# A fused attention and mixture-of-experts block: joined q/k projection with transposing loads, pad scatters in place of cleared slots, experts and ending in one block, and first-group maxima between the links of the routing

## The chip, the cores and the metric

The kernel runs on one core of a Trainium2 chip. The metric is the time of one execution on the device in microseconds (us). Before the change it is 1049.03 us, the median of three runs (1048.06 to 1050.42).

## The reference

The input x is 4 sequences of 1024 tokens with 256 features (T = 4096 tokens, 32 tiles of 128 tokens). All parts start from x:

```python
xn = layernorm(x)
s = attention(xn, Wqkv, Wout)      # 16 heads of 16, causal, q and k rotated (RoPE)
# routed feed-forward on the same xn: 8 experts, hidden 512
probs = softmax(xn @ gate_w.T)
weights, index = top_k(probs, 2); weights /= weights.sum()
y_e = (silu(xn @ w1[e].T) * (xn @ w3[e].T)) @ w2[e].T
ffn = sum over the two chosen e of weights[e] * y_e
out = x + s * silu(ffn)
```

Everything is float32; the kernel splits what has to be precise into a high and a low float16 part and multiplies the parts.

## The kernel before, in words

The program has four blocks, each ended by a barrier of all engines. Each engine has a queue of its own, and works it off strictly in order; what is written in the functions `@block.vector`, `@block.scalar`, `@block.tensor`, `@block.gpsimd` and `@block.sync` is the order of VectorE, ScalarE, TensorE, POOL (GpSimd) and SP. SP only issues DMAs. The engines wait for each other through counting semaphores.

**`project` (lines 56 to 397).** SP loads the joint weight of q, k, v and the gate, then x in four quarters, then the constants (identity, masks, cosines and sines). VectorE takes the weight's maximum, POOL reduces it over the partitions (L205), VectorE makes the scaled halves `wqg_h` and `wqg_l` (L293, L296). A software pipeline over 32 tiles follows: eight steps written out, then a loop over four steps at a time, then six steps to run empty. For a tile:
- VectorE normalises it, `xn` (L325); ScalarE rounds it to the high half in `xhl` (L268); POOL subtracts for the low half (L220). `xhl` is kept: it is later scattered to the experts' slots.
- TensorE turns the halves (L370), ScalarE copies them to `xT` (L243), TensorE multiplies (L383, L384; 12 matmuls).
- ScalarE copies v (L249) and the gate's logits (L250). VectorE rotates q and k with two products, `by_cos` and `by_sin` (L339, L342), POOL adds them to `qk` (L216), ScalarE copies the high half into the slots of `qaug` and `kaug` (L264, L265), VectorE subtracts for the low half (L330, one each for q and k). Each head has four slots of 16: high and low halves, and a slot that later carries row maxima.
- TensorE turns q and k (L394, 16 turns), ScalarE copies the turned q (`qst`, L256), VectorE the turned k (`kst`, L348). SP stores v per tile, the turned q and k per pair of tiles, and a block of zeros every fourth step (L169), which clears the slots of `xg_d` in HBM.

**`attention` (519 to 1028).** 16 groups (4 sequences x 4 sets of 4 heads), three sets of buffers. SP loads kT, qz and vt of three groups at once (L608 to L610), later ones three groups ahead. A group has 40 units. A unit of *maxima*: TensorE multiplies q and k into one of six PSUM slots, VectorE takes the row maxima (L734). A unit of *scores*: TensorE multiplies k and q again, with the maxima subtracted through the fourth slot; ScalarE takes the exponential (L721); TensorE multiplies by v (L959). Beside each score unit runs a maximum unit 18 units ahead, so the first group's 40 units and 18 of the second stand by themselves at the start. When a group's 40 are taken, `join` and `copy_rows` (L741, L751, L753) and a small DMA put the maxima into qz.

VectorE first does the *routing* (L812 to L855, `route`): 43 small operations in a chain, each waiting for the one ahead (`link`), that find the two experts of each token, count tokens per expert with a matmul by TensorE and eight prefix sums, and give each token's slot, padded to blocks of 256 per expert (39 blocks). TensorE waits for the routing's slots before it starts the maxima. Then POOL scatters each of the 32 tiles twice into `xg_d` (L653), adds up the absolute weights that ScalarE has written (24 matrices, `size`: L697 with DMAs from ScalarE's queue; POOL's sums: L662), VectorE takes the maxima of the three sums in group 4 (L773) and computes scales at group 5, and POOL scales and splits the 24 matrices (L679 to L683). ScalarE's 24 `size` operations all stand before its first exponential.

**`experts` (1051 to 1216).** 39 blocks of 256 slots: a transposing DMA brings xgT (L1100), TensorE multiplies (L1199, L1213), ScalarE and VectorE gate, POOL scatters the result rows to `y_d` (L1120).

**`ending` (1219 to 1364).** 16 pairs of tiles. Per pair SP loads o and the two expert results from HBM (L1291 to L1293), TensorE turns o and multiplies by Wout (L1354, L1362), VectorE weighs the expert results (L1325, L1335), ScalarE takes the silu (L1315), VectorE multiplies and adds x (L1329, L1340), SP stores (L1298).

## Time and profile before

| what | value |
|---|---|
| median of three runs | 1049.03 us |
| the profiled execution's own time | 1045.74 us |
| its span | 1043.7 us |
| TensorE (PE) busy | 889.6 us, 85% |
| VectorE (DVE) busy | 718.2 us, 69% |
| ScalarE (ACT) busy | 661.7 us, 63% |
| POOL busy | 399.6 us, 38% |

The profile is of one execution. The share over the whole span says little here, since the four blocks have different bounds; times by stage say more. Positions are us from the span's start: the projection ends at about 174, attention at about 657, the experts at about 974 and 983, where the ending begins. In a timeline row stand the start, the duration, the engine and line, the operation with its output and inputs, and in brackets the engine's idle time before it and what ended it ("issue": nothing that the profile shows).

### The profile page before, as it was taken

Reading aid. Unit: us, or ns where it says so; the run is one execution under the profiler, and the core shown is the slowest. Engines: PE = TensorE matmul, PEld = TensorE weight load, DVE = VectorE, ACT = ScalarE, POOL = GpSimd, SP = SyncE. Lnnn points to the kernel's source line nnn. Section 1 sums busy time; section 2 is a strip of 40 time slices with the busy share of each in tenths; the row PEclk is TensorE's granted clock in tenths of the full one; section 3 lists DMA queues with packets and bytes.
Section 4 is the critical chain, followed back from the end, with each engine's and each line's share of the span. In section 5 each row is a group of like instructions: output and inputs, shape, how many; then the busy total and the mean of one; then the engine's idle time right before and its main releaser. Section 6 shows DMA issues by size and latency. Waiting matters only on the chain. (4 is left out here: it accounts for less than half of the span.)

```text
span 1043.7 us, 29314 instructions
## 1 busy us (share of the span) xinstructions
PE 889.6 (85%) x10314; PEld 580.5 (56%) x10315; DVE 718.2 (69%) x1417; ACT 661.7 (63%) x1153; POOL 399.6 (38%) x347
## 2 busy tenths in 40 slices
PE   0589992437999999999999998799999999999276
PEld 0356662212444444444444443588888888888264
DVE  5699995966999999999999960234334334434177
ACT  0388883348999889999999999244444444444132
POOL 1445441567697039999840000022222222222100
PEclk9999995557999999999999999899999999999699
DMA  9399997994422245555522200652222222222397
GB/s 252 100 260 281 288 283 235 362 334 141 135 75 73 69 128 159 167 156 158 155 78 73 73 13 12 136 144 66 71 65 65 71 65 65 71 65 56 108 317 249
DMA packets 197556, 148.02 MB, mean 142 GB/s; under 512 B 84512, under 2 KB 173088, under 8 KB 197472
## 3 DMA queue, kind: packets, MB, share of 16 engines
q1 hardware_dynamic: 178624, 103.01, 36.9%
q0 software_dynamic: 10272, 31.24, 9.0%
q10 hardware_dynamic: 8576, 12.58, 3.6%
q8 instruction: 61, 1.00, 0.4%
q14 instruction: 23, 0.19, 0.1%
HBM read 73.59 MB, written 62.73 MB: 131 GB/s over the span
## 5 line engine op out<-in xcount | busy, mean ns | idle before, releaser
L721 ACT ACTIVATE probs<-psum,scales 128x512 f32<-128x512 f32 (+2 forms) x640 | 368.3, 664 | 31.9 <-PE psum L925 14.6
L734 DVE TENSOR_REDUCE row_max<-psum 128x1 f32<-128x512 f32 (+3 forms) x640 | 364.2, 631 | 27.8 <-PE psum L906 21.3
L921 PE MATMUL psum<-qz,kT 64*128 64x512 f16 (+3 forms) x768 | 216.3, 331 | 25.6 <-ACT probs L721 21.9
L902 PE MATMUL psum<-kT,qz 64*128 64x512 f16 (+3 forms) x768 | 219.0, 347 | 17.9 <-DVE row_max L734 9.2
L1199 PE MATMUL psum<-xgT,w_all 128*128 128x256 f16 x1872 | 213.0, 275 | 7.6 <-DMA xgT<-xg_d 7.6
L1120 POOL DMA_INDIRECT y_d<-ysb,row_of x78 | 74.9, 960 | 365.3 <-issue 201.8
L1199 PEld LDWEIGHTS psum<-xgT,w_all 128*128 x1872 | 184.2, 98 | 30.3 <-issue 7.9
L959 PE MATMUL psum<-probs,vt 128*32 128x256 f32 (+1 forms) x2560 | 190.5, 370 | 1.1 <-ACT probs L721 1.1
L921 PEld LDWEIGHTS psum<-qz,kT 64*128 64x128 f16 x768 | 68.7, 93 | 158.9 <-ACT probs L721 104.9
L1168 DVE SCALAR_TENSOR_TENSOR hf<-psum,escale,sil 128x512 f32<-128x512 f32 x78 | 58.6, 751 | 129.0 <-ACT sil L1136 126.7
L1136 ACT ACTIVATE sil<-psum,escale 128x512 f32<-128x512 f32 x78 | 53.6, 687 | 91.4 <-PE psum L1199 91.3
L1213 PE MATMUL psum<-w_all,hh 128*128 x624 | 108.6, 273 | 0.4 <-DVE hl L1170 0.4
L904 PE MATMUL psum<-masks 64*128 64x128 bf16 x512 | 101.0, 227 | 0.0
L923 PE MATMUL psum<-masks 64*128 64x128 bf16 x512 | 100.2, 217 | 0.0
L1142 ACT ACTIVATE hh<-hf 128x512 f16<-128x512 f32 x78 | 49.1, 629 | 73.6 <-DVE hf L1168 73.6
L1170 DVE TENSOR_TENSOR hl<-hf,hh 128x512 f16<-128x512 f32 x78 | 54.0, 693 | 55.6 <-ACT hh L1142 55.6
L906 PE MATMUL psum<-masks 64*128 64x64 bf16 x512 | 91.5, 197 | 0.0
L925 PE MATMUL psum<-masks 64*128 64x64 bf16 x512 | 91.1, 190 | 0.0
L1213 PE MATMUL psum<-w_all,hl 128*128 x312 | 85.1, 273 | 0.0
L902 PEld LDWEIGHTS psum<-kT,qz 64*128 64x128 f16 x768 | 69.3, 95 | 25.5 <-DVE row_max L734 15.9
L959 PEld LDWEIGHTS psum<-probs,vt 128*32 128x32 f32 x2560 | 50.6, 108 | 50.8 <-issue 18.3
L653 POOL DMA_INDIRECT xg_d<-w_all,slot_of x64 | 62.2, 972 | 34.1 <-issue 18.9
(156 smaller groups left out, 1421.5 us busy)
## 6 DMA issues: line engine op xcount, KB each, us to landing
xg_d<-zeros SPq DMA_DIRECT2D x8, 1285.0 KB, 10.2
v_d<-vaug SPq DMA_DIRECT2D x32, 256.0 KB, 4.6
qT_d<-qst SPq DMA_DIRECT2D x16, 512.0 KB, 4.0
kT_d<-kst SPq DMA_DIRECT2D x16, 512.0 KB, 4.7
kT<-kT_d SPq DMA_DIRECT2D x16, 512.0 KB, 4.5
qz<-qT_d SPq DMA_DIRECT2D x16, 512.0 KB, 6.0
vt<-v_d SPq DMA_DIRECT2D x16, 512.0 KB, 8.2
w_all<-y_d SPq DMA_DIRECT2D x32, 256.0 KB, 4.7
```

The costliest lines, as they stand in the source:

```text
L721: act.activation(to, unit_view(SLOT["S", g, k], heads, hi - lo), ACT.Exp, scale=score_scale).then_inc(s_taken, 1)
L734: dve.tensor_reduce(row_max[:, 1 - c, place(heads[0]):place(heads[-1]) + 1, i], view, AX, ALU.max).then_inc(m_taken, 1)
L902: m = pe.matmul(ps[:, n * w:end], qz[b][r, h // 2, i * P:(i + 1) * P], kT[b][r, h // 2, k0:k0 + w], start=True, stop=not masked)
L904: m = pe.matmul(ps[:, end - P:end], masks[r, 0], masks[r, 2], start=False, stop=False)
L906: m = pe.matmul(ps[:, end - P // 2:end], masks[r, 1], masks[r, 3, P // 2:P], start=False, stop=True)
L921: m = pe.matmul(ps[:, at:at + w], kT[b][r, h // 2, j * P:(j + 1) * P], qz[b][r, h // 2, lo:hi], start=True, stop=not masked)
L923: m = pe.matmul(ps[:, at:at + P], masks[r, 1], masks[r, 5], start=False, stop=False)
L925: m = pe.matmul(ps[:, at:at + P // 2], masks[r, 0], masks[r, 4, 0:P // 2], start=False, stop=True)
L959: m = pe.matmul(pv[c][32 * h:32 * h + 32, lo:hi], vt[g % 3][:, j, h, :], probs[(NV * g + part) % PROBS][:, h, lo:hi], start=first, stop=(j ...
L1120: pool.indirect_dma_start(out=y_d, out_offset=bass.IndirectOffsetOnAxis(ap=row_of[:, u, r:r + 1], axis=0), in_=ysb[:, u, r], in_offset=Non ...
L1199: m = pe.matmul(ps[:, c % 2 * B2:(c % 2 + 1) * B2], w_all[:, e, part, at:at + P], xgT[:, b, xo + k, :], start=k_ == 0, stop=k_ == 5)
L1213: m = pe.matmul(ps_y[u][:, r], hx[:, u, c, r * P:(r + 1) * P], w_all[:, e, part, 2048 + c * D:2048 + (c + 1) * D], start=k_ == 0, stop=k_ ...
```

## The change

It changes all four blocks; the arithmetic of attention's groups and of the experts stays.

1. *Projection.* All 37 steps are written out, without a loop. ScalarE centres x (`xc`) and makes the high half with the scale; VectorE makes the low half in one operation; POOL has only the preparations left. q and k go into one buffer `aug` with a pitch that lets one operation serve both. Nothing is turned: SP stores `aug` as it is (`qk_d`, 4 KB per token), and v without padding (17 columns per head instead of 32). No zeros are stored. The first tiles' statistics come ahead of the weights; the cosines and sines ahead of x's later quarters.
2. *Loads of the groups* turn while they load (`dma_start_transpose`). `vt` has heads 17 columns apart; a head's matmul takes 32 columns from there, so it reads into the next head's, whose results are not used.
3. *Routing.* Each link is followed by one unit of `first_rows`: the first group's 40 maxima, join, copy, then those of the second group. One prefix sum over a segmented row replaces eight. Six links find the 1792 unused slots, and POOL scatters zeros there (14 DMAs). TensorE no longer waits for the routing before the maxima.
4. *Weight sizes.* ScalarE sizes 4 matrices, then the exponential for the gates, then 12 more, and the last 8 within groups 0 to 3. The scales are taken at group 7 instead of 5.
5. *Experts and ending* are one block. x, o and Wout are loaded during the first experts; the pairs' y is loaded as soon as the last scatter has landed, eight pairs deep. ScalarE weighs the first expert result, VectorE adds the second; TensorE runs up to six pairs ahead.

```diff
 # project, gpsimd (in `step`)
-                    pool.tensor_tensor(qk[:, v], by_cos[:, b], by_sin[:, b], ALU.add).then_inc(s["qk_done"], 1)
...
-                    pool.tensor_tensor(xhl[:, n.times(1), D:2 * D], xn[:, u % 2], xhl[:, n.times(1), 0:D], ALU.subtract).then_inc(s["lo_done"], 1)
-            pipeline(pool, step)
 # project, scalar
+            def centred(n):
+                act.wait_ge(s["centre"], 1 if n < FIRST else 2)
+                if n >= 2:
+                    act.wait_ge(s["lo_done"], n - 1)
+                act.activation(xc[:, n % 2], xall[:, n], ACT.Identity, bias=centre[:, n:n + 1]).then_inc(s["xc_done"], 1)
...
+                    act.activation(xhl[:, n.at, 0:D], xc[:, u % 2], ACT.Copy, scale=rstd[:, 0, n.at:n.at + 1]).then_inc(s["hi_done"], 1)
+                if n.at + 1 < NT:
+                    centred(n.at + 1)
...
-                    act.activation(qst[:, c, :, h:h + P], ps_tq[:].bitcast(F16).rearrange("p (h t) -> p h t", h=8), ACT.Copy).then_inc(s["q_evac"], 1)
...
+                    act.activation(slots(v, 0, 0), both, ACT.Copy).then_inc(s["qk_hi"], 1)
+                    act.activation(slots(v, 1, 2), both, ACT.Copy).then_inc(s["qk_hi"], 1)
 # attention, sync
-                sp.dma_start(kT[g % 3][:], kT_d[pair:pair + 2, :, cols].rearrange("r p t -> p r t")).then_inc(load[g % 3], 16)
-                sp.dma_start(qz[g % 3][:], qT_d[pair:pair + 2, :, cols].rearrange("r p t -> p r t")).then_inc(load[g % 3], 16)
+                sp.dma_start_transpose(kT[g % 3][:], qk_d[rows_of, H * 64 + at * 64:H * 64 + (at + GH) * 64]).then_inc(load[g % 3], 16)
+                sp.dma_start_transpose(qz[g % 3][:], qk_d[rows_of, at * 64:(at + GH) * 64]).then_inc(load[g % 3], 16)
 # attention, gpsimd
+            pool.wait_ge(routed, PADDED)
+            pool.wait_ge(zero_set, 1)
+            for n in range(PADS):
+                pool.indirect_dma_start(out=xg_d, out_offset=bass.IndirectOffsetOnAxis(ap=pad_slot[:, n:n + 1], axis=0),
+                                        in_=zeros[:], in_offset=None).then_inc(zero_out, 16)
 # attention, scalar
-            for m in range(3 * E):
+            for m in range(EARLY):
+                if m == SIZED_FIRST:
+                    act.wait_ge(routed, EXP_AT)
+                    act.activation(per_token[:, 5], per_token[:, 4], ACT.Exp, scale=logit_scale[:]).then_inc(exped, 1)
+                size(m)
...
+                    if k in LATE_AT and EARLY + 2 * g + LATE_AT.index(k) < 3 * E:
+                        size(EARLY + 2 * g + LATE_AT.index(k))
 # attention, vector
+            def first_rows():
+                n = taken[0]
+                taken[0] += 1
+                if n < NU:
+                    maxima(0, n)
+                elif n == NU:
+                    join(0)
+                elif n == NU + 1:
+                    copy_rows(0)
+                elif n < NU + 2 + LEAD:
+                    maxima(1, n - NU - 2)
...
                     ins.then_inc(routed, 1)
+                    first_rows()
                     dve.wait_ge(routed, count[0])
 # experts and ending, sync
+            sp.wait_ge(y_out[0], 32 * ((NBLK + 1) // 2))
+            sp.wait_ge(y_out[1], 32 * (NBLK // 2))
+            for n in range(PAIRS + Y_RING + 2):
+                t = n - Y_RING - 2
+                if n < PAIRS:
+                    if n >= Y_RING:
+                        sp.wait_ge(f2_done, 2 * (n - Y_RING) + 2)
+                    sp.dma_start(y[:, n % Y_RING, 0], rows(y_d, 1 + 2 * P * n)).then_inc(y_in[n % Y_RING], 16)
...
 # constants: EARLY = 16, SIZED_FIRST = 4, LATE_AT = (12, 32), RANKS_AT = 18, PADS = 14
-SCALES_AT = 5
+SCALES_AT = 7
```

Where the change moves instructions, three places show it. The first is VectorE in one step of the projection, before (inside the loop; `kst` is the turned k, rows without an output are register work):

```order
L325 TENSOR_SCALAR xn<-w_all,mv,rstd 128x256
L328 REGISTER_ALU
L330 TENSOR_TENSOR qaug<-qk,qaug 128x16x16 [waits qk_hi]
L330 TENSOR_TENSOR kaug<-qk,kaug 128x16x16
L339 ISA [waits qk_done,qkv_done]
L339 TENSOR_TENSOR by_cos<-psum,cos_sb 128x512
L342 REGISTER_ALU
L342 TENSOR_TENSOR by_sin<-psum,sin_sb 128x512
L348 COPY kst<-psum 128x8x128 [waits k_out1,aug_done]
```

and in the change (`w_all` is here the memory of `xhl`):

```order
L316 TENSOR_TENSOR by_cos<-psum,cos_sb 128x512 [waits qk_done,qkv_done]
L319 TENSOR_TENSOR by_sin<-psum,sin_sb 128x512
L323 SCALAR_TENSOR_TENSOR w_all<-xc,rstd,w_all 128x256 [waits hi_done]
L329 TENSOR_TENSOR qk<-by_cos,by_sin 128x512 [waits qk_lo,rope_done]
L334 TENSOR_TENSOR aug<-qk,aug 128x2x16x16 [waits qk_hi]
```

The normalising and the copy of the turned k are gone, the addition of POOL has come in, and two subtractions have become one.

The second is VectorE at the start of attention, before (`row_max` are the maxima; the routing's last link is L855):

```order
L858 TENSOR_SCALAR scales<-pow 128x1
L860 TENSOR_SCALAR scales<-scales,pow 128x1 [waits at_scaled]
L861 TENSOR_SCALAR scales<-pow 128x1
L812 TENSOR_REDUCE per_token<-logits 128x32 [waits at_ones_set]
L813 TENSOR_TENSOR osb<-logits,per_token 128x256 [waits at_routed]
L814 TENSOR_TENSOR osb<-osb,small_sb 128x256 [waits at_routed]
...
L855 CAST expert_of<-per_block 128x39 [waits at_routed]
L734 TENSOR_REDUCE row_max<-psum 128x2 [waits at_m_ready,at_routed]
```

and in the change:

```order
L889 TENSOR_SCALAR scales<-pow 128x1
L891 TENSOR_SCALAR scales<-scales,pow 128x1 [waits at_scaled]
L892 TENSOR_SCALAR scales<-pow 128x1
L830 TENSOR_REDUCE per_token<-logits 128x32 [waits at_ones_set]
L736 TENSOR_REDUCE row_max<-psum 128x2 [waits at_m_ready]
L831 TENSOR_TENSOR osb<-logits,per_token 128x256 [waits at_routed]
L736 TENSOR_REDUCE row_max<-psum 128x2 [waits at_m_ready]
L832 TENSOR_TENSOR osb<-osb,small_sb 128x256 [waits at_routed]
```

The second link now stands behind the first maximum, which waits for TensorE (`at_m_ready`).

The third is TensorE there, before (L978 and L979 count the tokens):

```order
L978 MATMUL psum<-both,rank_w 128x256 [waits at_routed,at_ones_set]
L979 MATMUL psum<-both,rank_w 128x256
L902 MATMUL psum<-kT,qz 128x128 [waits at_zeroed,at_load0,at_routed]
L902 MATMUL psum<-kT,qz 128x128
L904 MATMUL psum<-masks 128x128 x2
```

and in the change, its first rows and, after 18 units, the counting:

```order
L929 MATMUL psum<-kT,qz 128x128 [waits at_zeroed,at_load0,at_ones_set]
L929 MATMUL psum<-kT,qz 128x128
L931 MATMUL psum<-masks 128x128 x2
...
L1008 MATMUL psum<-both,rank_w 128x256 [waits at_routed]
L1009 MATMUL psum<-both,rank_w 128x256
L929 MATMUL psum<-kT,qz 128x512 [waits at_m_taken]
```

The maxima no longer wait for the routing, but for the first load alone; the counting has moved behind 18 of them.

## Rows read from the trace of the kernel before

**Rows 1.** Stages: length, busy of PE, PEld, DVE, ACT, POOL; PEclk, DMA share, GB/s

```profile
34.00:168.00 134.00, 117.45 (x1024) 79.30 (x1024) 126.69 (x235) 104.56 (x223) 63.27 (x65) 0.97 0.91 249
174.00:191.00 17.00, 2.16 (x18) 0.80 (x18) 14.80 (x48) 5.72 (x6) 1.93 (x5) 0.50 0.94 320
191.00:226.00 35.00, 20.54 (x179) 9.83 (x179) 33.82 (x65) 12.88 (x13) 26.47 (x29) 0.50 1.03 347
226.00:241.00 15.00, 0.00 (x0) 0.00 (x0) 0.00 (x0) 8.23 (x9) 8.48 (x10) 0.50 0.91 299
661.00:971.00 310.00, 309.11 (x2808) 275.52 (x2806) 121.86 (x234) 128.85 (x195) 72.94 (x76) 0.99 0.31 78
994.00:1044.00 50.00, 34.49 (x177) 27.11 (x174) 38.49 (x87) 16.24 (x29) 0.00 (x0) 0.97 0.86 278
```

**Rows 2.** Timeline of the start: last weight operation on VectorE, first subtraction on POOL

```profile
15.88 1.97 DVE L296 SCALAR_TENSOR_TENSOR wqg_l<-wqg_f,rscale,wqg_h 128x1536 f16<-128x1536 f32 x2
...
33.38 1.26 POOL L220 TENSOR_TENSOR w_all<-xn,w_all 128x256 f16<-128x256 f32 x2 [7.65 <-issue]
```

**Rows 3.** Timeline of VectorE in the steady projection

```profile
132.41 0.68 DVE L339 TENSOR_TENSOR by_cos<-psum,cos_sb 128x512 f32<-128x512 f32 x1
133.01 0.67 DVE L342 TENSOR_TENSOR by_sin<-psum,sin_sb 128x512 f32<-128x512 f32 x1
...
134.20 1.06 DVE L325 TENSOR_SCALAR xn<-w_all,mv,rstd 128x256 f32 x1
135.18 0.85 DVE L330 TENSOR_TENSOR qaug<-qk,qaug 128x256 f16<-128x256 f32 x1
135.96 0.41 DVE L330 TENSOR_TENSOR kaug<-qk,kaug 128x256 f16<-128x256 f32 x1
```

**Rows 4.** Groups by line, ScalarE: busy us, mean ns, idle before and what ended it

```profile
L256 ACT ACTIVATE qst<-psum 128x1024 f16<-128x1024 f16 x32 | 32.8, 1025 | 17.7 <-PE psum L394 17.7
L697 ACT ACTIVATE w_all<-stage 128x1024 bf16<-128x1024 f32 x24 | 25.3, 1056 | 34.9 <-DMA stage<-in_w1t 15.4 <-DMA stage<-in_w2t 11.5 <-DMA stage<-in_w3t 8.0
L268 ACT ACTIVATE w_all<-xn 128x256 f32 (+1 forms) x32 | 13.1, 409 | 2.7 <-DVE xn L325 2.7
```

**Rows 5.** Border of attention: page's DMA issues (us to landing), then timeline of SP and PE

```profile
kT_d<-kst SPq DMA_DIRECT2D x16, 512.0 KB, 4.7
...
174.13 0.38 SPq L608 DMA_DIRECT2D kT<-kT_d  x1
...
241.64 0.61 PE L921 MATMUL psum<-qz,kT 64*128 64x512 f16 x1 [16.86 <-ACT probs L721]
```

**Rows 6.** A transposing load: issue, and the DMA queue from 694 to 696.5 (packets, MB)

```profile
657.39 1.37 SPq L1100 DMA_TRANSPOSE xgT<-xg_d  x1
...
q1 hardware_dynamic: 1328, 0.26, 57.5%
```

**Rows 7.** Stores of the 16 groups: duration min/median/max in ns, first and last start

```profile
L621 SPq DMA_DIRECT2D o_d<-osb x16: 372/415/461, 285.0 to 654.0; - x16
```

**Rows 8.** Timeline of POOL's last scatter and first sum, and VectorE's first weight maximum

```profile
274.57 0.97 POOL L653 DMA_INDIRECT xg_d<-w_all,slot_of  x1 [0.30 <-issue]
...
282.79 2.13 POOL L662 TENSOR_TENSOR w_all<-w_all 128x1024 f32<-128x1024 f32 x1 [0.15 <-POOL w_all L658]
...
345.74 1.22 DVE L773 TENSOR_REDUCE amax_k<-w_all 128x1 f32<-128x1024 f32 x1
```

**Rows 9.** Timeline around the ending (POOL, SP, DVE), and its DMA queue from 976 to 1044

```profile
973.31 0.96 POOL L1120 DMA_INDIRECT y_d<-ysb,row_of  x1 [0.30 <-issue]
...
982.79 0.38 SPq L1274 DMA_DIRECT2D wo<-in_woutt  x1
...
1036.36 0.68 DVE L1329 TENSOR_TENSOR r<-psum,sg 128x512 f32<-128x512 f32 x1
1036.95 0.87 DVE L1335 SCALAR_TENSOR_TENSOR f<-w_all,gates,f 128x256 f32<-128x256 f32 x2
...
q1 hardware_dynamic: 17680, 17.04, 78.4%
```

More of the change, by code:

```diff
@@ L118, in pipeline @@
         def pipeline(eng, step):
[L119 to L124 removed]
+            for n in range(NT + REST):
                 step(Count(None, n), n % 4)
@@ L385, in step @@
                     m.then_inc(s["qkv_done"], 1)
-                t, b = n - REST, (u - REST) % 2
-                if live(t):
-                    pe.wait_ge(s["qk_lo"], t.times(2, 2))
-                    after(pe, s["q_evac"], t.times(1))
-                    after(pe, s["k_evac"], t.times(1))
-                    for aug, ps in ((qaug, ps_tq), (kaug, ps_tk)):
-                        for c in range(8):
-                            m = pe.matmul(ps[:].bitcast(F16)[:, c * P:(c + 1) * P], aug[:, b, 2 * c:2 * c + 2].rearrange("p h e d -> p (h e d)"), ident[:],
-                                          is_transpose=True, start=True, stop=True)
-                    m.then_inc(s["aug_done"], 1)
             pipeline(pe, step)
@@ L508 @@
 SLOTS = NBLK * SLOT_BLOCK
+PADS = (SLOTS - 2 * T) // P
 WCOLS = 3 * 1024
@@ L512, with attention @@
 EXP_AT = 14
+RANKS_AT = 18
 SCALES = 8
-SCALES_AT = 5
+SCALES_AT = 7
+EARLY = 16
+SIZED_FIRST = 4
+LATE_AT = (12, 32)
 STAGE_ROWS = (2, 2, 4)
-ROUTED = 14 + 3 + 1 + 8 + 1 + 6 + 2 + 6
-def attention(nc, psum, qT_d, kT_d, v_d, o_d, ident, ident_f, masks, pow2, w_all, xg_d, wts, escale, xhl, logits, rank_f, small, gates,
+ROUTED = 14 + 3 + 1 + 2 + 1 + 6 + 2 + 6
+PADDED = ROUTED + 6
+def attention(nc, psum, qk_d, v_d, o_d, ident, ident_f, masks, pow2, w_all, xg_d, wts, escale, xhl, logits, rank_f, small, gates,
               slot_of, expert_of, xhl_id):
@@ L862, in _ @@
             route()
-            for p in range(NU):
-                maxima(0, p)
-            join(0)
-            copy_rows(0)
-            for p in range(LEAD):
-                maxima(1, p)
+            while taken[0] < NU + 2 + LEAD:
+                first_rows()
             for g in range(GROUPS):
@@ L938, in slot_free, with maxima_ahead @@
                         pe.wait_ge(rows_copied, g + 1)
-            def maxima_ahead(g, first):
-                for p in range(0, first, 2):
+            def maxima_ahead(g, a, z):
+                for p in range(a, z, 2):
                     for m in (p, p + 1):
@@ L1031, in halves, with experts_and_ending @@
         return n if self.loop is None else self.loop * k + n
-def experts(nc, psum, w_all, escale, expert_of, ident, xg_d, y_d, spare_rows, x, xs, late_in):
+PAIRS = NT // 2
+Y_RING, S_RING, OUT_RING = 8, 6, 4
+AHEAD = 5
+def experts_and_ending(nc, psum, w_all, escale, expert_of, xg_d, y_d, spare_rows, x, o_d, woutt, out, ident_f, gates):
     with ExitStack() as ctx:
@@ new lines, in turn, with product @@
+            def turn(n):
+                if n >= 2:
+                    pe.wait_ge(oT_done, n - 1)
+                for j in range(2):
+                    for c in range(2):
+                        at = (2 * j + c) * P
+                        m = pe.transpose(ps_t[n % 2][:, at:at + P], os_[:, 2 * n + j, c * P:(c + 1) * P], ident_f[:])
+                m.then_inc(o_turned, 1)
+            def product(n):
+                pe.wait_ge(oT_done, n + 1)
+                if n >= S_RING:
+                    pe.wait_ge(r1_done, n - S_RING + 1)
+                elif n >= 4:
+                    pe.wait_ge(y_done, NBLK)
+                for j in range(2):
+                    for c in range(2):
+                        m = pe.matmul(ps_s[n % S_RING][:, j * D:(j + 1) * D], oT[:, n % 2, (2 * j + c) * P:(2 * j + c + 1) * P], wo[:, c, :], start=c == 0, stop=c == 1)
+                m.then_inc(s_done, 1)
@@ L1368, in moe_attention_kernel @@
+            pe.wait_ge(o_in, 64)
+            pe.wait_ge(wo_in, 16)
+            for n in range(PAIRS):
+                turn(n)
+                if n >= 1:
+                    product(n - 1)
+            product(PAIRS - 1)
 def moe_attention_kernel(nc, x, wqkvg, w1t, w3t, w2t, woutt, rope_cos, rope_sin, ident16, ident32, mask_values, ranks_f, small, token_ids, spare_rows, out):
```

498 lines of the change are left out of this document (223 added, 275 removed).

## The prediction

> **What bounds the kernel now.** I read the busy times by stage first [rows 1]; the reader is to see there which engine fills each stretch, because each has a bound of its own. From 34 to 168 us (the projection) VectorE is busy 126.69 of 134 us and TensorE 117.45. From 174 to 226 us VectorE works almost without a gap, 14.80 of 17 us on the routing and 33.82 of 35 on the first maxima. From 226 to 241 us VectorE and TensorE are idle while ScalarE is busy 8.23 of 15 us. From 661 to 971 us TensorE is busy 309.11 of 310: the experts, which the change leaves alone. The ending (994 to 1044) is the only stretch where no engine is near full and the DMA share is 0.86. The clock of TensorE is at its lower level of 1.2 GHz (0.50) from 174 to 241 us, while it has little to do.
>
> I then read the timeline at each border. At the start, the weights are ready at 15.88 + 1.97 = 17.85 us, but tile 0's low half is made by POOL, whose first subtraction starts at 33.38 us after 7.65 us of idle time that nothing in the profile explains; TensorE's first instruction waits for it [rows 2]. In the steady projection VectorE issues seven operations per tile, one behind the other [rows 3]: by_cos 0.60 us (132.41 to 133.01), by_sin and kst 1.19 together (133.01 to 134.20), xn 0.98, qaug 0.78, then kaug (0.41 long; operations follow about 0.07 before the one ahead has ended, so 0.34): 3.9 us. Five of the seven rows stand there, one of each kind but kst. Thus 32 tiles take 125 us, and VectorE alone sets that.
>
> **The change, part by part.** The profiled execution took 1045.74 us around its span of 1043.7; the median of the three runs is 1049.03. I work out differences and take them off the median.
>
> *Projection.* From VectorE go xn (0.98), kst (half of the 1.19) and the two halves' subtractions (0.78 + 0.34); it gets the low half of x (one 256-wide two-input operation: 0.34, as kaug), the qk addition that was POOL's and one joint 512-wide subtraction (0.60 each: the by_cos spacing is the nearest 512-wide row). Per tile 0.60 + 0.60 + 0.34 + 0.60 + 0.60 = 2.74, say 2.8 us. POOL has nothing left in the loop. TensorE loses 16 transposes per tile. ScalarE's 104.56 us of the stage lose the copy of 1.025 us (32.8) and gain one centring copy per tile, 32 x 0.409 = 13.1 [rows 4]: 84.9, or 2.65 us per tile, just below VectorE. So I keep VectorE as the bound.
>
> Start: statistics, the root and the inversion now stand ahead of the weights in VectorE's queue, but they fill the wait for the all-reduce, so the weights end at about 18.5 instead of 17.85. The first low half follows directly: no POOL, and the masks are no longer waited for. From 18.5 VectorE has 32 x 2.8 = 90 us, the other tiles' statistics (6 x 1.4), aggregates (1.9) and inversion (1.0), some 101 in all; about 4 for the first product to arrive and for the x quarters that are now queued behind the cosines; 2 for the last tile's halves; 4.7 for the last store to land (today's kT store [rows 5], same size); under 1 for the barrier. The projection ends at about 129 instead of 174.1, where today's attention issues its first load [rows 5]. Gain 45 us. Ends: 3.3 us per tile gives 16 us less (29), 2.6 gives 6 more (51).
>
> *Routing and first maxima.* Today: some 16.4 us of links, 34.6 of 58 maxima, then TensorE waits 16.86 us for a ScalarE that still sizes weights [rows 5]: the first exponential comes 66.8 us after the attention's start. In the new order the second link stands behind the first maximum, which needs the first load. That load is now two transposing DMAs and one plain. What the trace has of this kind is the experts' xgT, half the size: issuing takes 1.37 us, and 0.26 MB in 2.5 us keeps the DMA engines 57.5% busy [rows 6], about 1.4 us of full use. So between 2 x 1.4 + 2 = 5 us and, with issue doubled twice, v behind and the weights' 1.5 MB beside it, 15; I take 10, since the first three weight fetches compete. Then VectorE needs 15 for the links (seven scans fewer, seven small links more, the gaps between links now filled) and 34.6 for the maxima: 10 + 49 = about 59. ScalarE now sizes 16 of 24 matrices first; at today's pace (25.3 us busy and 34.9 of waiting for 24 [rows 4], 2.5 each) that is 40 us, plus a wait for the exponential's input in the middle; it is hidden under the 59, and would cost directly if it were late. Gain 66.8 - 59 = 8 us; ends 0 and 15. TensorE has time for both clocks there: it waits for VectorE in any case.
>
> *Groups.* ScalarE takes eight sizings (1.056 us [rows 4], plus a DMA issue and a drain) in the first four groups, two in each. A group takes (654.0 - 285.0) / 15 = 24.6 us [rows 7], with ScalarE over 90% busy and TensorE nearer full. Some 3.3 us more per group against 2 of slack: loss 5 us, ends 0 and 13. The group loads become transposes, two per group, hidden unless they pass 12 us each.
>
> *POOL's chain.* Scattering starts 26 us later after the attention's start: the load's 10 us and 35 maxima of 0.60 stand before it, less 5 of links. 14 pad scatters of 0.97 + 0.30 us are added (18 us). The delay of the scales by two groups (49 us) covers this: today the sums end at 282.79 + 24 x 2.1 = 333, and VectorE wants them at 345.74 [rows 8], a margin of 12. New: -26 - 18 + 49 - 8 + 5 = 14 with the order as planned, less 8 if POOL again sits idle before its first addition as at 33.38. Cost zero; what covers it is that margin of 6 to 14 us.
>
> *Ending.* Today the last y scatter is issued at 973.31 and lands about 3 us later; the barrier and the first load put 982.79 between [rows 9], and the ending then moves 17.04 MB at 78.4% of the DMA engines. In the change the 4 MB of o and the weights come in during the experts, TensorE goes on without a pause, and 12.6 MB are left from 977. At the stage's 278 GB/s that is 45 us; with the engines full, 17.04 MB in 0.784 x 68 us, 39. VectorE's rows give 0.59 + 0.87 + 0.68 = 2.1 us per pair (the last addition is as long as the product) with f1 moved to ScalarE, ScalarE and TensorE about the same, so 2.3 to 2.5 per pair, 16 x 2.4 = 38. First y at 980, 38 for the pairs, 4 for the last chain and 3 for the last store: 1025 instead of 1043.7. Gain 19; ends 14 (DMA sets it) and 24.
>
> Sum: 45 + 8 - 5 + 19 = 67. 1049 - 67 = **982 us**.
>
> **Rivals.** (1) *ScalarE or the stores pace the projection.* For it: 2.65 against 2.8 is close, and the 249 GB/s of the stage shows that DMA matters; against it: a tile now writes 0.65 MB instead of 1.09 (no zeros, narrower v). At 3.3 us per tile 16 us are lost: 998 us. The Trainium skill, "ScalarE: Activation LUTs", section "What ACT_TABLE_LOAD costs", says that each per-partition pointer operand adds about 93 ns to an activation; the centring and the scaled copy would have one each, and by it ScalarE would need 2.65 + 0.19 = 2.84 us and become the bound by a little. The rows here have no pair that differs in that alone. I give this 15%.
>
> (2) *POOL is late.* If scattering and sums take 20 us longer than worked out, VectorE waits in group 6 behind its first weight maximum, with all later maxima queued behind it, and TensorE behind those. The loss is the excess over the margin, about 10 us: 992 us. 8%.
>
> (3) *Slower: the transposing loads bound the groups.* Two per group, from rows of 512 bytes that lie 4 KB apart, a pattern that no row shows. It decides when two take longer than a group plus the gain divided over 16 groups, 24.6 + 67/16 = 28.8, so at 14.4 us for one. At 20 us each the groups would take 40 and the kernel 1049 - 67 + 16 x 15.4 = 1228 us. Against it: xgT, half the size, is through the engines in 2.5 us [rows 6], so the double would be in 5, a third of that. 3%.
>
> (4) *Everything at the good ends*: 51 + 12 - 2 + 22 = 83, so 966, or below if the tiles run at 2.6. 8%.
>
> That the change does less than it says could only be in the routing: if the first load came at 15 us, the interleaving would gain nothing there; that is in the ends above.
>
> **How the numbers follow.** The forecast has 66%, its own range 968 to 996. The range reaches to (1), (2) and (4) and somewhat beyond their centres: 958 to 1004. Outside lie (3), (1) with the ending at its end as well, and (4) with 2.5 us per tile: less than 2 in 10. A measurement of this kernel can tell about 0.2%, 2 us, from no change. Only (3) is slower: 0.03; between, 0.01; faster 0.96.
>
> **What would show it.** Right: VectorE's by_cos spacing in the projection at 2.7 to 2.9 us without idle time, TensorE's first matmul near 20 us, the attention's first load near 129; the first exponential 55 to 62 us behind that, with VectorE stalled some 9 us once, at its first maximum; o_d stores 24.6 us apart from the fifth group on and 1 to 2 us more before; the first y load within 1 us of the last scatter's landing, and some 47 us from there to the end. Wrong: idle time of VectorE for ScalarE at each tile (rival 1), for POOL in group 6 (rival 2), or of TensorE for the transposed loads at each group's start (rival 3).

## The result and the profile after

The changed kernel takes 1005.59 us, the median of four runs (1003.85 to 1008.33); the kernel before took 1049.72 on the same chip. The ratio is 0.9575, 95% interval 0.9536 to 0.9615. The profiled execution took 1007.03 us around a span of 1005.0. The kernel is faster by 44 us, where 67 were forecast, and lies above the forecast's range of 968 to 996. The two traces are 38.7 us apart (1043.7 and 1005.0). One execution of all that follow, the longest of the five without interleaving (1048.80 us), had a lower mean granted clock (0.922, the others 0.927 to 0.930) and is left out of that run's median; that run's only trace is of it, so its waits are read for their kind alone. Both traces, cut at the same events:

| stretch (us) | before | forecast | after |
|---|---|---|---|
| start to the attention's first load | 174.1 | 129 | 128.8 |
| to the first exponential of the scores | 66.8 | 59 | 65.0 |
| to the experts' first matmul | 419.9 | 425 | 444.7 |
| to the issue of the last result scatter | 312.5 | 312.5 | 318.4 |
| to the end of the span | 70.4 | 51 | 48.1 |

The projection came out as forecast and the ending better; the forecast was lost in between. By stage (columns as in [rows 1]):

```profile
34.00:118.00 84.00, 68.81 (x444) 39.71 (x444) 81.83 (x173) 75.68 (x192) 0.00 (x0) 0.96 0.58 214
129.00:152.00 23.00, 0.51 (x13) 0.55 (x15) 0.69 (x3) 5.51 (x5) 1.58 (x8) 0.50 1.13 209
152.00:194.00 42.00, 20.74 (x179) 9.39 (x173) 41.55 (x104) 13.10 (x14) 11.45 (x12) 0.50 0.94 253
194.00:638.00 444.00, 411.79 (x6105) 184.96 (x6105) 369.84 (x705) 387.44 (x681) 257.94 (x190) 0.97 0.43 106
639.00:951.00 312.00, 306.95 (x2783) 272.16 (x2781) 121.63 (x234) 126.44 (x194) 71.16 (x74) 0.99 0.36 91
959.00:1005.00 46.00, 30.67 (x167) 26.53 (x165) 32.57 (x64) 29.53 (x61) 0.00 (x0) 0.88 0.82 274
```

VectorE fills the projection (81.83 of 84) and the maxima (41.55 of 42). Between them lie 23 us in which TensorE and VectorE do next to nothing (0.51 and 0.69 us) and the DMA share is above 1. VectorE in the steady projection, which answers to [rows 3]:

```profile
61.20 0.69 DVE L316 TENSOR_TENSOR by_cos<-psum,cos_sb 128x512 f32<-128x512 f32 x1
61.80 0.69 DVE L319 TENSOR_TENSOR by_sin<-psum,sin_sb 128x512 f32<-128x512 f32 x1
62.39 0.49 DVE L323 SCALAR_TENSOR_TENSOR w_all<-xc,rstd,w_all 128x256 f16<-128x256 f32 x1
62.79 0.70 DVE L329 TENSOR_TENSOR qk<-by_cos,by_sin 128x512 f32<-128x512 f32 x1
63.39 0.70 DVE L334 TENSOR_TENSOR aug<-qk,aug 128x512 f16<-128x512 f32 x1
63.99 0.70 DVE L316 TENSOR_TENSOR by_cos<-psum,cos_sb 128x512 f32<-128x512 f32 x1
```

Five operations and no idle time: 63.99 - 61.20 = 2.79 us per tile. The border to the attention, which answers to [rows 5] (timelines of SP, VectorE and ScalarE):

```profile
128.81 3.82 SPq L594 DMA_TRANSPOSE kT<-qk_d  x1
132.68 7.38 SPq L595 DMA_TRANSPOSE qz<-qk_d  x1
140.11 0.58 SPq L596 DMA_DIRECT2D vt<-v_d  x1
140.74 9.87 SPq L594 DMA_TRANSPOSE kT<-qk_d  x1
...
152.21 0.43 DVE L736 TENSOR_REDUCE row_max<-psum 128x2 f32<-128x256 f32 x1 [22.15 <-PE psum L933]
...
193.80 0.69 ACT L723 ACTIVATE probs<-psum,scales 128x512 f32<-128x512 f32 x1 [9.06 <-PE psum L952]
```

VectorE waits 22.15 us at its first maximum, with the whole routing queued behind it. What the loads took from issue to landing, in 128 to 152 us, 257 to 273 us and 452 to 468 us (DMA issues of each window):

```profile
kT<-qk_d SPq DMA_TRANSPOSE x2, 16.5
...
vt<-v_d SPq DMA_DIRECT2D x1, 272.0 KB, 9.6
...
kT<-qk_d SPq DMA_TRANSPOSE x1, 6.4
qz<-qk_d SPq DMA_TRANSPOSE x1, 8.8
...
kT<-qk_d SPq DMA_TRANSPOSE x1, 4.3
```

With little beside it a transposing load lands in 4.3 us; beside POOL's scatters and one weight fetch in 6.4 and 8.8; at the start, among seven weight fetches of 512 KB and the other groups' loads, in 16.5 (group 1's kT, issued at 140.74; the view gives no time for the other). The issue takes long too: SP's queue is held 3.82 and 7.38 us by the first two transposes, so vt goes out 11.3 us behind kT; a plain load held it 0.38 us before [rows 5]. In the groups this shows as waits of TensorE that the kernel before does not have (timeline of PE), and the clock falls behind them (windows of the 6 and 8 us that follow; the clock is the number after the five engines):

```profile
239.34 0.21 PE L948 MATMUL psum<-qz,kT 64*128 64x128 f16 x1 [4.17 <-DMA vt<-v_d]
272.09 0.26 PE L948 MATMUL psum<-qz,kT 64*128 64x128 f16 x1 [3.99 <-DMA vt<-v_d]
408.96 0.21 PE L948 MATMUL psum<-qz,kT 64*128 64x128 f16 x1 [1.84 <-DMA vt<-v_d]
```

```profile
239.00:245.00 6.00, 5.66 (x65) 2.02 (x65) 3.06 (x7) 3.12 (x6) 4.59 (x5) 0.72 0.31 111
272.00:280.00 8.00, 7.91 (x87) 2.98 (x89) 4.74 (x10) 4.31 (x8) 6.11 (x7) 0.67 0.31 107
```

The first store of o comes 52.6 us after the first exponential (44.1 before), the second 33.1 later (25.6 before); later the period is mostly 25.6 us as it was. In the stretch in which VectorE takes the weights' maxima and group 6 waits for its load, three periods are 27.5, 29.8 and 27.4 (27.5, 27.8 and 25.7 before). In the experts, VectorE's row numbers wait for a scatter, and TensorE for VectorE (two timelines; then DMA issues of 690 to 700 us and of 740 to 760 us):

```profile
698.36 0.16 DVE L1274 SCALAR_TENSOR_TENSOR dump<-row_in,spare 128x2 f32<-128x2 int32 x1 [5.02 <-DMA y_d<-ysb,row_of]
...
699.52 2.79 PE L1320 MATMUL psum<-xgT,w_all 128*128 128x256 f16 x24 [1.65 <-DVE hf L1265]
```

```profile
y_d<-ysb,row_of POOLq DMA_INDIRECT x2, 5.5
...
y_d<-ysb,row_of POOLq DMA_INDIRECT x6, 2.4
```

While 1 MB of o is loaded beside it a scatter lands in 5.5 us, otherwise in 2.4. The ending, which answers to [rows 9] (POOL, SP, VectorE):

```profile
956.88 0.96 POOL L1194 DMA_INDIRECT y_d<-ysb,row_of  x1 [0.30 <-issue]
...
959.28 0.37 SPq L1175 DMA_DIRECT2D w_all<-y_d  x1
...
979.99 0.69 DVE L1301 TENSOR_TENSOR w_all<-w_all,xs 128x512 f32<-128x512 f32 x1 [3.74 <-DMA out<-w_all]
...
987.03 0.69 DVE L1294 TENSOR_TENSOR w_all<-psum,w_all 128x512 f32<-128x512 f32 x1
...
989.07 0.68 DVE L1294 TENSOR_TENSOR w_all<-psum,w_all 128x512 f32<-128x512 f32 x1
```

The first y load follows the last scatter by 2.4 us (the ending's first load by 9.5 before), and a pair takes 2.04; one wait of 3.74 us for an earlier store of `out` lies in between.

### The profile page after: what moved, and what is told of

The parts are those of the page before. It is cut to its first block and busy times, and to the rows that moved or that the text cites. A ratio compares the mean times of both kernels' runs of the same rounds, so it can differ in the third digit from the quotient of the medians.

```text
span 1005.0 us, 27010 instructions
## 1 busy us (share of the span) xinstructions
PE 859.0 (85%) x9802; PEld 546.4 (54%) x9803; DVE 677.2 (67%) x1355; ACT 656.4 (65%) x1185; POOL 350.1 (35%) x310
## 5 line engine op out<-in xcount | busy, mean ns | idle before, releaser
L736 DVE TENSOR_REDUCE row_max<-psum 128x1 f32<-128x512 f32 (+3 forms) x640 | 369.2, 632 | 52.4 <-PE psum L933 42.5
L929 PE MATMUL psum<-kT,qz 64*128 64x512 f16 (+3 forms) x768 | 222.0, 348 | 50.4 <-DMA vt<-v_d 33.6
L948 PE MATMUL psum<-qz,kT 64*128 64x512 f16 (+3 forms) x768 | 220.0, 334 | 22.6 <-DMA vt<-v_d 10.7
L986 PE MATMUL psum<-probs,vt 128*32 128x256 f32 (+1 forms) x2560 | 195.1, 378 | 1.1 <-ACT probs L723 1.1
```

What stands on the lines that cost most here:

```text
L736: dve.tensor_reduce(row_max[:, 1 - c, place(heads[0]):place(heads[-1]) + 1, i], view, AX, ALU.max).then_inc(m_taken, 1)
L929: m = pe.matmul(ps[:, n * w:end], qz[b][r, h // 2, i * P:(i + 1) * P], kT[b][r, h // 2, k0:k0 + w], start=True, stop=not masked)
L948: m = pe.matmul(ps[:, at:at + w], kT[b][r, h // 2, j * P:(j + 1) * P], qz[b][r, h // 2, lo:hi], start=True, stop=not masked)
L986: m = pe.matmul(pv[c][32 * h:32 * h + 32, lo:hi], vt[g % 3][:, j, h * VCOLS:h * VCOLS + 32], probs[(NV * g + part) % PROBS][:, h, lo:hi], ...
```

## The experiments

Each kernel is the changed one with the edit shown. The kernel before took 1051 to 1053 us (medians) beside them and 1049.72 beside the changed one, so a difference of up to some 4 us between two runs says nothing by itself.

**Is the first load slow by itself, or through the weights?**

```diff
 # attention, scalar
+            act.wait_ge(load[0], 48)
             for m in range(3):
                 fetch(m)
```

> ScalarE issues its first weight fetch only when group 0's load has landed; all else as in the changed kernel. Theory (the load is slow because 3 MB of weights share the DMA engines with it; undisturbed one transposing load lands in 4.3 us): first maximum at 138 to 141 us instead of 152.2, first exponential at 181 to 184, 992 to 996 us. Rival (a transposing load from rows 4 KB apart is slow by itself, issue of 4 to 10 us): first maximum at 147 or later, sizing ends later, 1004 to 1012 us.

Measured: 995.80 us (991.13 to 998.84). Timelines of SP, VectorE and ScalarE:

```profile
128.47 1.91 SPq L594 DMA_TRANSPOSE kT<-qk_d  x1
...
138.16 0.43 DVE L737 TENSOR_REDUCE row_max<-psum 128x2 f32<-128x256 f32 x1 [8.42 <-PE psum L934]
...
185.30 0.69 ACT L724 ACTIVATE probs<-psum,scales 128x512 f32<-128x512 f32 x1 [2.78 <-PE psum L953]
```

The wait falls from 22.15 to 8.42 us and the first maximum stands 9.7 us behind the first issue, so the weight fetches made the load late. The time is inside the theory's range. The first exponential gains 8.5 us, not the 10 to 13 expected: the routing now waits 5.55 us for the gates' exponential, which stands behind four sizings.

**What is the interleaving worth?** It is taken back alone (the gates' exponential then comes after one sizing, so that the links do not wait for four):

```diff
-RANKS_AT = 18
+RANKS_AT = 0
-SIZED_FIRST = 4
+SIZED_FIRST = 1
 # attention, vector, in link
                     ins.then_inc(routed, 1)
-                    first_rows()
                     dve.wait_ge(routed, count[0])
 # attention, tensor
-            pe.wait_ge(load[0], 48)
             pe.wait_ge(zeroed, 4)
-            maxima_ahead(0, 0, RANKS_AT)
...
+            pe.wait_ge(load[0], 48)
             maxima_ahead(0, RANKS_AT, NU)
```

> The interleaving alone is taken back: all links of the routing stand ahead of the first maximum again, and the count of tokens ahead of the wait for the first load; the exponential for the gates comes after 1 sizing instead of 4, since the routing would otherwise stand 12 us for it. Theory (the first transposing load, not VectorE, sets the start: VectorE stands 22.15 us for it, and the links would lie in that wait): routing over by 150 us, first maximum still near 152, first exponential at 183 to 187 instead of 193.8, 996 to 999 us in all. Rival (the maxima fill the gaps between links, as the change means it): the first exponential comes 5 to 10 us later than now, 1010 to 1015 us.

Measured: 1034.29 us, the median of four (1032.17 to 1036.76; with the fifth, 1048.80, it is 1035.85), 29 us slower than the changed kernel: neither value. Timelines of POOL, SP and PE, and the landing of group 1's kT in 150 to 180 us:

```profile
143.74 1.31 POOL L644 DMA_INDIRECT xg_d<-w_all,slot_of  x1 [13.06 <-DVE per_expert L873]
...
141.06 21.14 SPq L594 DMA_TRANSPOSE kT<-qk_d  x1
...
202.32 0.29 PE L928 MATMUL psum<-kT,qz 64*128 64x128 f16 x2 [22.24 <-DMA vt<-v_d]
230.82 0.58 PE L947 MATMUL psum<-qz,kT 64*128 64x512 f16 x1 [20.42 <-DMA qz<-max_rows]
```

```profile
kT<-qk_d SPq DMA_TRANSPOSE x1, 35.5
```

The routing is over at 146.5 us as expected, and that is the harm: POOL scatters from 143.7 us on, before groups 1 and 2 are loaded, and three of their four transposes now take 18 to 21 us each to issue. TensorE waits 22.24 us for group 1; group 0's row maxima wait in SP's queue behind the same loads, another 20.42. A new theory: the interleaving pays because it holds the scatters back. The next run lets it decide.

```diff
 # attention, gpsimd (on top of the run above)
             pool.wait_ge(routed, ROUTED)
+            pool.wait_ge(load[1], 48)
+            pool.wait_ge(load[2], 48)
```

> The run with the interleaving alone taken back (1035.85 us), and one thing more: POOL's scatters wait until the loads of groups 1 and 2 have landed. ScalarE's weight fetches compete with the loads as in the changed kernel. Theory (in that run the scatters, which began at 143.7 us, starved the transposing loads of groups 1 and 2, 18 to 36 us each): no wait over 5 us of TensorE for group 1's load, first exponential at 184 to 192 us, 996 to 1008 us in all. Rival (the weight fetches did it, or the order of VectorE's work): first exponential at 205 or later, 1020 us or more.

Measured: 1006.52 us (1004.14 to 1009.93). Two waits of POOL give back 28 of the 29 us, inside the theory's range, and the kernel without interleaving is as fast as the one with it. Timelines of ScalarE, POOL and PE:

```profile
184.63 6.77 ACT L725 ACTIVATE probs<-psum,scales 128x512 f32<-128x512 f32 x12 [0.51 <-PE psum L953]
...
184.22 1.31 POOL L646 DMA_INDIRECT xg_d<-w_all,slot_of  x1 [53.65 <-issue]
...
228.36 0.26 PE L949 MATMUL psum<-qz,kT 64*128 64x128 f16 x1 [3.29 <-DMA vt<-v_d]
...
264.34 0.26 PE L949 MATMUL psum<-qz,kT 64*128 64x128 f16 x1 [5.61 <-DMA vt<-v_d]
297.62 0.26 PE L949 MATMUL psum<-qz,kT 64*128 64x128 f16 x1 [4.98 <-DMA vt<-v_d]
```

The first exponential comes 9 us earlier than in the changed kernel, since the links lie in the load's wait. The groups take it back: the scatters run until 291 us, beside three later loads.

**Both kinds of traffic kept away from the first loads, without interleaving** (this and the weights' wait; the gates' exponential ahead of all sizing):

```diff
 # attention, scalar (on top of the run above)
+            act.wait_ge(routed, EXP_AT)
+            act.activation(per_token[:, 5], per_token[:, 4], ACT.Exp, scale=logit_scale[:]).then_inc(exped, 1)
+            act.wait_ge(load[0], 48)
             for m in range(3):
                 fetch(m)
```

> The routing stands ahead of the maxima again, but the traffic is kept apart: the gates' exponential ahead of all sizing, ScalarE's fetches behind group 0's load, POOL's scatters behind the loads of groups 0 to 2. Against the run with the interleaving alone taken back (1035.85 us) it tells whether the order of VectorE's work or the scatters beside the loads cost the 30 us. Theory (the scatters did): each of the six transposes lands within 12 us, first maximum at 146 to 149, first exponential at 177 to 182, 986 to 994 us. Rival (the order itself): first exponential at 195 or later, 1010 us or more.

Measured: 999.64 us (996.27 to 1000.12). It is 35 us faster than the run with the order alone, but 6 to 14 us above the expectation: the first exponential is at 182.52 us, half a us behind the forecast's end, and TensorE then waits 4.48 and 5.94 us for the loads of groups 3 and 4, which I had left out. With interleaving and the same wait of ScalarE it is 995.80, and the pair before differs by 1 us: the order of VectorE's work is worth at most some 4 us once the scatters are held back, and the ranges of both pairs overlap. In neither pair is the order the only difference: the kernels without interleaving also hold the scatters and move the gates' exponential.

**Which load is late in the groups?**

```diff
 # attention, sync, the load of vt
-                ... .rearrange("(n p) d -> p n d", p=P)).then_inc(load[g % 3], 16)
+                ... .rearrange("(n p) d -> p n d", p=P)).then_inc(vload[g % 3], 16)
 # attention, tensor
+                if chunk == 0:
+                    pe.wait_ge(vload[g % 3], 16 * (g // 3 + 1))
...
-                            pe.wait_ge(load[beside[0] % 3], 48 * (beside[0] // 3 + 1))
+                            pe.wait_ge(load[beside[0] % 3], 32 * (beside[0] // 3 + 1))
```

> vt gets a semaphore of its own, which only the first product with v waits for; the maxima wait for kT and qz alone. Theory (in groups 1, 2 and 6 TensorE waits for vt, which is issued behind both transposes and lands last, though the maxima do not read it): the idle times of 4.17, 3.99 and 1.84 us go below 1 each and the clock does not fall there, 995 to 1000 us. Rival (the transposes themselves are late): the idle times shrink by less than 1 us each, 1003 to 1006 us.

Measured: 996.77 us (994.01 to 1005.17). Of group 2's wait (timeline of PE):

```profile
264.26 0.21 PE L949 MATMUL psum<-qz,kT 64*128 64x128 f16 x1 [2.56 <-DMA qz<-qk_d]
```

Group 1's wait is gone, 1.03 of 1.84 us are left in group 6 and 2.56 of 3.99 in group 2, and it is now the transposing load that TensorE waits for. The time is as expected; the waits fell below 1 us in group 1 alone. So vt was the last of the three, and beside the scatters (group 2) and three weight fetches of POOL (group 6, issued at 394 to 396 us in the changed kernel) the transposes are late as well. One reason why vt is last stands in the changed kernel's timeline of SP, for the load that group 1 waited for:

```profile
224.48 2.00 SPq L594 DMA_TRANSPOSE kT<-qk_d  x1
...
228.89 0.59 SPq L596 DMA_DIRECT2D vt<-v_d  x1
```

vt goes out 4.4 us behind kT, because SP is held by the issue of the two transposes.

**Is it the time between issue and need?**

```diff
-LEAD = 18
+LEAD = 12
```

> One number of the changed kernel: the maxima run 12 units ahead of the scores instead of 18. Theory (a group's load is late against the unit that first needs it, and 6 units of some 0.62 us give it 3.7 us more): the waits of 4.17, 3.99 and 1.84 us fall below 1 us each, 6 maxima fewer stand ahead of the first exponential (3 to 4 us earlier, 190), if ScalarE's sizing is through by then; 993 to 999 us. Rival (what is late is late by more than that, or the rows of maxima now come too late for the scores): as many waits under other names, 1003 us or more.

Measured: 996.21 us (994.84 to 1003.47). No wait for a load over 0.7 us is left in the groups, and the first exponential is at 191.42 instead of 193.80. One wait of 1.02 us for the row maxima has come in. A group's load is issued when the last values of the group whose buffers it takes are through, beside unit 5 of the next group, and is needed at unit 22 of that (28 here). In the changed kernel that was 224.48 to 235.17 us for group 3, the end of the idle time before 239.34 less 4.17: 10.7 us for three transfers, not the 24.6 of a group. The whole is inside the theory's range.

**The price of the transposing loads as a whole**

```diff
-                sp.dma_start_transpose(kT[g % 3][:], qk_d[rows_of, H * 64 + at * 64:H * 64 + (at + GH) * 64]).then_inc(load[g % 3], 16)
-                sp.dma_start_transpose(qz[g % 3][:], qk_d[rows_of, at * 64:(at + GH) * 64]).then_inc(load[g % 3], 16)
+                sp.dma_start(kT[g % 3][:], qk_d[2 * g * P:2 * g * P + 2 * P, 0:S].rearrange("(r p) t -> p r t", r=2)).then_inc(load[g % 3], 16)
+                sp.dma_start(qz[g % 3][:], qk_d[2 * g * P:2 * g * P + 2 * P, 0:S].rearrange("(r p) t -> p r t", r=2)).then_inc(load[g % 3], 16)
...
-            dve.tensor_scalar(scales[:, 0:1], pow2[:, 0:1], 2.0 ** -8, None, ALU.mult).then_inc(scaled, 1)
+            dve.tensor_scalar(scales[:, 0:1], pow2[:, 0:1], 2.0 ** -60, None, ALU.mult).then_inc(scaled, 1)
```

> kT and qz come by plain loads of the same 512 KB each in pieces of 2 KB, untransposed, so that attention computes with other numbers (its exponential with a smaller scale); everything else is the changed kernel. This prices the transposing loads as a whole. Theory (they cost the start and the three waits): first maximum at 137 to 142 us, no idle time of TensorE over 1 us in groups 1, 2 and 6, first exponential to first expert matmul 422 to 428 us instead of 444.7, 972 to 982 us in all. Rival (the eight late sizings and the new beat of the groups cost it): that stretch stays over 436 us, and the whole over 990.

Measured: 981.30 us (979.84 to 984.56), 24 us less. The first maximum is at 141.06, the first exponential at 182.63 and the first expert matmul at 614.11, 431.5 us on: between the two expectations for that stretch, and the whole is in the theory's range. So against plain loads in pieces of 2 KB the transposing ones cost 13 us in the groups and 11 at the start, where the first maximum stands 12.5 us behind the first load instead of 23.4, with the weight fetches beside it in both. The load that is issued in 224.48 to 228.89 above goes out within 0.9 us here (213.31 to 214.24). Stage 131 to 141 us, of the changed kernel and of this one (columns as in [rows 1]):

```profile
131.00:141.00 10.00, 0.00 (x0) 0.00 (x0) 0.00 (x0) 2.73 (x3) 0.00 (x0) 0.50 1.17 240
```

```profile
131.00:141.00 10.00, 0.67 (x14) 0.69 (x16) 0.00 (x0) 3.17 (x3) 0.00 (x0) 0.50 1.07 363
```

The DMA engines are full in both, but carry 240 GB/s with the transposes and 363 without. The Trainium skill, "Advanced Engine Details and Errata", section "X-Bar Transpose (TRN2)", says that transposing transfers are as fast as plain ones; for rows of 512 bytes that lie 4 KB apart, beside other traffic, this trace does not agree. How much of the difference is the turning and how much the smaller pieces no run separates: plain loads of 512-byte rows were not tried. One wait is left here, 2.74 us in group 2, for vt, whose pieces of 272 bytes the run leaves alone.

**The late sizings**

```diff
-EARLY = 16
+EARLY = 24
```

> All 24 sizings stand ahead of the first scores' exponential, none in the groups. Theory (two sizings cost the first groups about 2 to 3 us each, 7 in all; the sizings at 1.6 us each end 13 us later): the first exponential moves from 193.8 to 197 to 200, the first two groups lose less, with the load waits of groups 1 and 2 still there, 1002 to 1006 us in all. Rival (late sizings are the larger part of the 24.9 us that the groups lost): 990 to 996 us.

Measured: 1006.75 us (1003.55 to 1012.48). The first exponential moves to 199.03 us, 5.2 later; the groups take 432.7 us instead of 444.7, but 3.8 of those 12 us are shorter load waits (2.85 and 1.47 us in groups 1 and 2 instead of 4.17 and 3.99). The whole is just above the theory's range and far from the rival's: nothing is won. Late sizings cost the groups at most the other 8 us, and ahead of the groups they cost as much.

**The experts**

```diff
-        PEELED = 9
+        PEELED = 21
...
+                if n.loop is None and 5 <= n.at <= 20:
+                    a, z = (n.at - 5) * NT // 16, (n.at - 4) * NT // 16
+                    sp.dma_start(os_[:, a:z], o_d[a * P:z * P, :].rearrange("(t p) d -> p t d", p=P)).then_inc(o_in, 16)
```

> o comes in 16 pieces of 256 KB behind blocks 5 to 20 of the experts instead of 4 of 1 MB behind blocks 5 to 8 (for that 21 steps instead of 9 are written out). Theory (a 1 MB piece holds the result scatter beside it up, 5.3 us to landing instead of 2.4, VectorE waits for that scatter and TensorE for VectorE): the waits of 0.94, 1.65 and 1.54 us of TensorE in blocks 5 to 8 are gone, first expert matmul to last scatter's issue 313 us instead of 318.35, 999 to 1002 us in all. Rival (the waits come from what else is late there, or from bytes and not their lumps): 317 to 319 us in that stretch, 1004 to 1007 in all.

Measured: 1006.02 us (998.31 to 1009.95). In the profile the waits are gone and the stretch takes 311.4 us instead of 318.4 (634.74 to 946.09), as the theory has it. The timed runs do not show these 7 us, since their spread, 12 us, is larger; their median lies in the rival's range. So it was tried again where the loads are quiet, below.

**Joined**: the weights' wait (here for kT and qz alone), the gates' exponential after 2 sizings, vt apart with kT and qz fetched as soon as the scores are through, and o in 16 pieces.

```diff
-SIZED_FIRST = 4
+SIZED_FIRST = 2
 # attention, sync
-                    sp.wait_ge(v_done, max(VALUES_TAKEN[g, n] for n in range(NV)))
+                    sp.wait_ge(s_ready, NU * (g + 1))
                     start(g + 3)
+                    sp.wait_ge(v_done, max(VALUES_TAKEN[g, n] for n in range(NV)))
+                    start_v(g + 3)
...
```

> Four edits together: ScalarE's weight fetches wait for group 0's load, the gates' exponential comes after 2 sizings, vt has its own semaphore and kT and qz are fetched as soon as the scores that read them are through (5 units earlier), and o comes in 16 pieces. Theory (each takes away a wait of its own): first maximum near 138, first exponential at 179 to 182, no load wait over 1 us in groups 1 to 8, experts' stretch 313 us, 974 to 982 us in all, below every kernel so far. Rival (the waits only change their place, since the bytes stay): 988 us or more.

Measured: 968.91 us (965.60 to 970.73), ratio to the kernel before 0.9191 (0.9147 to 0.9235): 37 us faster than the changed kernel, the best of all, and 5 us below the expectation. Timelines of VectorE, ScalarE and PE:

```profile
136.32 0.43 DVE L744 TENSOR_REDUCE row_max<-psum 128x2 f32<-128x256 f32 x1 [6.73 <-PE psum L941]
...
180.44 6.15 ACT L731 ACTIVATE probs<-psum,scales 128x512 f32<-128x512 f32 x11 [0.51 <-ACT w_all L700]
...
607.96 5.28 PE L1329 MATMUL psum<-xgT,w_all 128*128 128x256 f16 x26 [7.57 <-DMA xgT<-xg_d]
```

No load wait over 0.7 us is left. The groups take 427.5 us, 17 less than in the changed kernel; the first exponential now follows ScalarE's last sizing directly, so that is the next place to look. The same without the edit on o:

> The four edits joined (968.91 us), without the one on o: it comes in 4 pieces of 1 MB behind blocks 5 to 8 again. The run on o alone shortened the experts' stretch by 7 us in its profile, but its timed runs did not show it, since the start varied more. Theory: 974 to 977 us, with waits of TensorE for VectorE in blocks 5 to 8 of 4 to 6 us in all. Rival (the lumps cost nothing on the whole): 967 to 971 us.

Measured: 975.55 us (974.59 to 982.95), as the theory has it: the 1 MB pieces cost 6.6 us, with waits of 0.90, 1.54 and 1.68 us of TensorE in the experts.

## Why the prediction was wrong, step by step

- *Projection, 45 us*: right, 45.3. VectorE runs at 2.79 us per tile without idle time, TensorE starts at 19.07, the first load at 128.81. The mechanism came as told; that the 129 was met to 0.2 us is luck, since the terms as printed add up to 130 to 131. Rival (1) did not come: ScalarE was busy 75.68 of 84 us, 2.5 per tile, where 2.65 were worked out. Its scaled copy and its centring (timeline of ScalarE):

```profile
59.64 0.51 ACT L225 ACTIVATE w_all<-xc,rstd 128x256 f16<-128x256 f32 x1
60.18 0.51 ACT L215 ACTIVATE xc<-w_all,centre 128x256 f32<-128x256 f32 x1
```

  The copy without a pointer operand took 0.409 us [rows 4], 0.10 less. That agrees with the 93 ns which the Trainium skill, "ScalarE: Activation LUTs", section "What ACT_TABLE_LOAD costs", gives for one. ScalarE stayed below VectorE all the same, because the 2.65 without them was too high.
- *Routing and first maxima, 8 us*: wrong in its first term. "I take 10, since the first three weight fetches compete" was 23, outside the ends of 5 and 15. I scaled xgT's load [rows 6], which had the DMA engines nearly to itself. What the runs showed in its place: without the weight fetches beside it it was 9.7, with plain loads beside them 12.5. The other terms were 7 us too long and covered half of that: 41.6 us from the first maximum to the first exponential, where 49 were counted for everything behind the load. The gain was 1.8 us.
- *Groups, loss of 5*: wrong, 24.9, and this is most of the miss. The sizings cost what was said, about 4.7 (in the joined run the first store of o comes 46.1 us behind the first exponential, 2.0 later than before, and the next three periods are 1.5, 0.6 and 0.6 us above 25.57). What failed is "hidden unless they pass 12 us each": the two transposes and vt together had some 11 us, on one semaphore, and in groups 1, 2 and 6 they took 12 to 15 from the first issue, beside scatters or weight fetches. The two runs without load waits give 13 (LEAD = 12) and 17 us (joined) of it back. About 3 us more lie in the last group, where TensorE's clock was at 0.50 from 609 to 615 us: from the end of its last wait of 1.76 us (607.22) to the experts' first matmul 31.3 us passed, 28.4 before. The 24.6 us of a group were a mean that short last periods pull down; the steady period is 25.6 in both traces, which changes nothing in the difference.
- Rival (3) named the mechanism, but its condition, which no row gave, was wrong: it compared a load with a group's period, 14.4 us for one. It decides at some 11 us for three transfers, and since only the excess in a few groups counts, it costs far less than the 1228 us said.
- *POOL's chain, nothing*: right. (The sum as printed gives 2; its 14 holds today's margin of 12 as well.) The sums end at 341 us, VectorE wants them at 367, a margin of 26 where 6 to 14 were forecast, since the groups were late themselves.
- *The experts*, "which the change leaves alone": wrong by 6 us. The change put 4 MB of o behind their first blocks, and I hid that transfer by the stage's DMA share of 0.31, a mean. With o in small pieces the stretch is 311.4 and 312.3 us, with the 1 MB pieces 317 to 321 in every run here.
- *Ending, 19 us*: 22.3, inside its ends; a pair takes 2.04 us instead of 2.3 to 2.5.
- Not foreseen at all was what the interleaving does. It was costed as filled gaps between links; the runs show 0 to 4 us for the order itself and 28 for the scatters that it delays past the first loads.

## What to carry to other kernels

A transfer's price is read where it will run: ask what else is on the DMA engines between its issue and its first use, and how long that is in the program's own order, not how long a period is. Before an order of work is credited with what an engine does in it, look at what it lets other engines start: here an earlier end of the routing cost 29 us, until two waits held the scatters back. And loads that are needed at different times want semaphores of their own.

## What the runs showed of the hardware

- A transposing load of 512 KB from rows 4 KB apart landed in 4.3 us with little beside it, in 16.5 among plain weight fetches and other loads, and in 35.5 beside fetches and indirect scatters together. Plain loads of 512 KB suffered too: in the kernel before kT and qz landed in 4.5 and 6.0 us (medians of 16), and in at most 12.8 and 14.5, at the start beside the weight fetches.
- The issue of such a transposing load held SP's queue 2.0 and 2.3 us (kT and qz, medians of 16), that of a plain load of the same size 0.37 and 0.47 in the kernel before. What is issued behind it in that queue starts later by as much.
- An indirect scatter of 128 rows of 1 KB landed in 2.4 us, and in 5.3 to 5.5 beside a plain load of 1 MB, in 2.6 beside pieces of 256 KB.
- After waits of some 4 us TensorE's clock was between its two levels on the mean of the next 6 to 8 us (0.72 and 0.67). In the last group a wait of 1.76 us was followed by 0.50 for 6 us in the changed kernel and by 1.00 in the kernel before; the joined run had 0.50 there, and the same run with o in 1 MB pieces 1.00. Why is open.
